# Linear attention: both normalisations of a layer applied by ScalarE as scale and shift, the shifts made by VectorE four tiles at once

**Profiler page.** The page is one execution under the profiler, slowest core; times in us unless marked ns, Lnnn a source line. Parts: engine busy times, 40 slices in busy tenths (PEclk is TensorE's granted clock), DMA queues, the critical chain, the costliest instruction groups (busy, mean ns, idle before and its releaser), DMA issues. The chain is left out here.

```text
span 2637.8 us, 38500 instructions
## 1 busy us (share of the span) xinstructions
PE 2134.2 (81%) x13649; PEld 1315.3 (50%) x13649; DVE 1864.3 (71%) x4667; ACT 1168.1 (44%) x1936; POOL 621.8 (24%) x463
## 2 busy tenths in 40 slices
PE   4788888888769998889997888888882768888746
PEld 2576766666654443454444666666661521111334
DVE  5667777677556555555547777776778989999678
ACT  2444444444235443144442333333330269999622
POOL 3444344443220000100002444343441000000120
PEclk9888988989779999689998999999996879999978
DMA  1110111101015443035441000000000040000000
GB/s 59 34 35 18 36 25 29 35 19 35 19 29 131 124 122 81 1 79 130 122 113 40 21 20 20 20 20 9 20 11 0 4 160 33 24 25 17 19 1 16
DMA packets 75208, 115.68 MB, mean 44 GB/s; under 512 B 27707, under 2 KB 54131, under 8 KB 67059
## 3 DMA queue, kind: packets, MB, share of 16 engines
q1 hardware_dynamic: 75059, 113.72, 16.7%
HBM read 102.68 MB, written 11.01 MB: 43 GB/s over the span
## 5 line engine op out<-in xcount | busy, mean ns | idle before, releaser
L2241 DVE TENSOR_REDUCE qc_mx<-ps 128x1 f32<-128x1024 f32 x256 | 298.9, 1217 | 17.7 <-PE ps L2257 17.6
L2216 ACT ACTIVATE qc_E<-ps,qc_mx 128x1024 f32<-128x1024 f32 x256 | 285.0, 1115 | 28.1 <-DVE qc_mx L2241 27.9
L1098 DVE TENSOR_TENSOR moe_sg<-moe_sg,moe_us 128x512 f32<-128x512 f32 x192 | 132.3, 693 | 222.7 <-ACT moe_us L1195 222.6
L1191 ACT ACTIVATE moe_sg<-ps 128x512 f32<-128x512 f32 x192 | 114.7, 597 | 192.2 <-PE ps L1147 191.9
L2257 PE MATMUL ps<-qa_qs,qa_ks 64*128 64x512 bf16 x512 | 155.7, 392 | 53.4 <-ACT qc_E L2216 44.1
L1147 PE MATMUL ps<-moe_zT,moe_w 128*128 128x512 f32 x384 | 198.4, 598 | 0.0
L1150 PE MATMUL ps<-moe_zT,moe_w 128*128 128x512 f32 x384 | 197.4, 596 | 0.0
L1157 PE MATMUL ps<-moe_sg,moe_w 128*128 128x512 f32 x384 | 192.1, 592 | 0.0
L2266 PE MATMUL ps<-qc_E,qc_vz 128*32 128x512 f32 x1024 | 140.9, 625 | 6.6 <-DVE qc_vz L2235 3.8
L833 PE MATMUL ps<-la_h1T,la_W 128*128 128x512 f32 x256 | 123.5, 628 | 23.9 <-ACT la_hid L841 15.8
L2257 PEld LDWEIGHTS ps<-qa_qs,qa_ks 64*128 64x128 bf16 x512 | 28.1, 95 | 226.3 <-ACT qc_E L2216 210.6
(11 more groups left out here) (407 smaller groups left out, 4671.2 us busy)
## 6 DMA issues: line engine op xcount, KB each, us to landing
moe_cb<-moe_rows SPq DMA_DIRECT2D x30, 768.0 KB, 5.7
gdn_Ab<-gdn_blocks SPq DMA_DIRECT2D x16, 1024.0 KB
moe_cb<-moe_rows SPq DMA_DIRECT2D x32, 512.0 KB, 6.5
moe_cb<-moe_rows SPq DMA_DIRECT2D x30, 256.0 KB, 5.8
moe_w<-in_moe_w SPq DMA_DIRECT2D x48, 128.0 KB, 2.1
la_W<-in_la_W SPq DMA_DIRECT2D x16, 256.0 KB, 2.9
qa_qs<-qk_rows SPq DMA_DIRECT2D x8, 512.0 KB, 3.9
qa_ks<-qk_rows SPq DMA_DIRECT2D x8, 512.0 KB, 4.8
```

What stands on the lines that cost most here:

```text
L1098: e.tensor_tensor(sg[:, r, :], sg[:, r, :], us[:, r, :], ALU.mult).then_inc(s["au"], 1)
L1191: e.activation(sg[:, r, :], ps[:, 2 * m % 4, :], ACT.Silu).then_inc(s["silu"], 1)
L2216: e.activation(E[:, t % 3, h, :], slot(u), ACT.Exp, bias=mx[:, u % 8:u % 8 + 1], accum_out=zs[:, u % 8:u % 8 + 1]).then_inc(s["drained"], 1)
L2241: e.tensor_reduce(mx[:, u % 8:u % 8 + 1], slot(u), AX, ALU.max, negate=True).then_inc(s["mx"], 1)
```

**Timings so far.**

| what | value |
|---|---|
| time, median of 3 runs | 2637.58 us (2636.67 to 2640.05) |
| the profiled execution's own time | 2639.61 us |
| its span | 2637.8 us |
| busy over the span: TensorE, VectorE, ScalarE, GpSimd | 81%, 71%, 44%, 24% |
| first transposition of the first layer starts | 1417.3 us |
| last application of the second normalisation starts | 1991.0 us |
| VectorE applying the first normalisation, 128 tiles | 58.6 us, mean 520 ns, least 333 ns |
| VectorE applying the second, 128 tiles | 49.9 us, mean 452 ns, least 334 ns |

**Reference program.**

```python
def layer(h, p):
    q = _phi((h @ wq + bq_).reshape(b, s, H, DH))
    k = _phi((h @ wk + bk_).reshape(b, s, H, DH))
    v = (h @ wv + bv_).reshape(b, s, H, DH)
    kv = jnp.einsum('bshd,bshm->bhdm', k, v)
    z = 1.0 / (jnp.einsum('bshd,bhd->bsh', q, k.sum(axis=1)) + 1e-06)
    att = jnp.einsum('bshd,bhdm,bsh->bshm', q, kv, z).reshape(b, s, d)
    h = h + att @ wo + bo_
    h = _ln(h, g1_, be1_)          # (x - m) * rsqrt(v + 1e-05) * g + b
    y = jax.nn.gelu(h @ w1 + c1_, approximate=False) @ w2 + c2_
    return (_ln(h + y, g2_, be2_), None)
```

**Modification.** VectorE no longer applies the normalisations inside the layers. For each group it makes four shifts, minus mean times the power, in one instruction (`ln_shift`), and ScalarE applies scale and shift tile by tile (`ln_apply_act`). The places in ScalarE's order are fixed: the first normalisation's groups 0 and 1 ahead of the first take of h1T, groups 2 and 3 ahead of the second and third; the second normalisation's group 0 ahead of the last four gelus, and groups 1 to 3 behind them. The normalisations ahead of the layers and behind them stay on VectorE.

```diff
--- before.py
+++ after.py
@@ -131,6 +131,21 @@
         else:
             e.tensor_scalar(k["dst"][:, t, :], k["src"][:, t, :], k["mv"][:, t, 0:1], r,
                             ALU.subtract, ALU.mult).then_inc(k["out"], 1)
+
+
+def ln_shift(c, e, k, nmr, shift, g, base):
+
+    e.wait_ge(k["rs"], base * NG + g + 1)
+    e.scalar_tensor_tensor(nmr[:, GT * g:GT * g + GT], k["mv"][:, GT * g:GT * g + GT, 0], -1.0,
+                           k["rstd"][:, GT * g:GT * g + GT], ALU.mult, ALU.mult).then_inc(shift, 1)
+
+
+def ln_apply_act(c, e, k, nmr, shift, g, base):
+
+    e.wait_ge(shift, base * NG + g + 1)
+    for t in range(GT * g, GT * g + GT):
+        e.activation(k["dst"][:, t, :], k["src"][:, t, :], ACT.Identity, bias=nmr[:, t:t + 1],
+                     scale=k["rstd"][:, t:t + 1]).then_inc(k["out"], 1)
 
 
 def transpose_group(c, e, src, bank, g):
@@ -1677,7 +1692,8 @@
     s = {n: c.sem("la_" + n) for n in (
         "wA", "wB", "wF", "ones", "prepA", "prepB", "tr", "hT", "g0", "base1", "q", "q1", "qe", "qf",
         "kvp", "kv1", "ke", "kf", "s", "KV", "num", "den", "rec", "at", "tra", "att", "wo", "y1",
-        "tr2", "h1T", "g1", "base2", "f0", "f1", "f2", "f3", "f4")}
+        "tr2", "h1T", "g1", "base2", "f0", "f1", "f2", "f3", "f4", "shA", "shB")}
+    nmrA, nmrB = sb("nmrA", [P, NT]), sb("nmrB", [P, NT])
     ps = c.ps
     NA, NB = 8, 5
 
@@ -1838,10 +1854,10 @@
                 ln_stats(c, e, lna, 0, l)
                 divide(3)
                 for g in range(1, NG):
-                    ln_apply(c, e, lna, g - 1, l)
+                    ln_shift(c, e, lna, nmrA, s["shA"], g - 1, l)
                     add1(e, l, g)
                     ln_stats(c, e, lna, g, l)
-                ln_apply(c, e, lna, NG - 1, l)
+                ln_shift(c, e, lna, nmrA, s["shA"], NG - 1, l)
                 for g in range(NG):
                     e.wait_ge(mlp["down"], l * NG + g + 1)
                     e.wait_ge(s["base2"], l * NG + g + 1)
@@ -1849,8 +1865,8 @@
                     e.wait_ge(mlp["out"], l * NG + g + 3)
                     ln_stats(c, e, lnb, g, l)
                     if g:
-                        ln_apply(c, e, lnb, g - 1, l)
-                ln_apply(c, e, lnb, NG - 1, l)
+                        ln_shift(c, e, lnb, nmrB, s["shB"], g - 1, l)
+                ln_shift(c, e, lnb, nmrB, s["shB"], NG - 1, l)
 
             e.wait_ge(s["wF"], 16)
             e.wait_ge(lnb["out"], NT * NL1 + NT)
@@ -2026,13 +2042,21 @@
                     e.wait_ge(s["tra"], n + g + 1)
                     e.activation(attT[:, g * 512:(g + 1) * 512], ps[:, 6 + g % 2, :], ACT.Copy).then_inc(s["att"], 1)
                 e.wait_ge(s["wB"], l * 64 + 64)
+                ln_apply_act(c, e, lna, nmrA, s["shA"], 0, l)
+                ln_apply_act(c, e, lna, nmrA, s["shA"], 1, l)
                 for g in range(NG):
+                    if g >= 1 and g + 1 < NG:
+                        ln_apply_act(c, e, lna, nmrA, s["shA"], g + 1, l)
                     e.wait_ge(s["tr2"], n + g + 1)
                     e.activation(h1T[:, g * 512:(g + 1) * 512], ps[:, 6 + g % 2, :], ACT.Identity,
                                  bias=colB[:, 1:2], scale=colB[:, 0:1]).then_inc(s["h1T"], 1)
                     if g:
                         mlp_act(c, e, mlp, g - 1, n + g - 1)
+                    if g == NG - 1:
+                        ln_apply_act(c, e, lnb, nmrB, s["shB"], 0, l)
                 mlp_act(c, e, mlp, NG - 1, n + NG - 1)
+                for g in range(1, NG):
+                    ln_apply_act(c, e, lnb, nmrB, s["shB"], g, l)
 
 
 HB, DH = 16, 8
```

**Effect.** Run time went up by 2.4%.

The changed kernel took 2701.22 us (median of 4 runs, 2695.54 to 2701.62) against 2637.12 us before: 64 us slower, a ratio of 1.024 with an interval of 1.0224 to 1.0256. The forecast was 2668 us, with a range that ended at 2692 us. The profile is that of the shortest of the four executions, 2695.54 us.

The account below looks back on a forecast made before the run. Bound by chains through TensorE, ScalarE and VectorE in turn, once a layer, eight times: 3.3 - 0.4 + 1.0, near 3.9 us a layer, 31 us in eight, giving 2668 us, range 2648 to 2692, 0.89 slower.

Parts of the forecast that it names:

- the later start of the MLP: First normalisation: ScalarE applies groups 0 and 1 before taking h1T, so the take and whole MLP start 3.3 us later a layer.
- four applications on ScalarE: First normalisation: estimated at 1.6 us, from the 290 ns plain 128x128 copy plus the extra for scale and bias.
- slow q, k and v products: Second normalisation: products begin after TensorE has idled, at a clock of 0.50, estimated to cost 1 us more a layer.
- a shift, the applications of two groups, the take of hT and the q product: Second normalisation: ScalarE's chain after the change, near 5.4 us, against 5.75 us for VectorE from first applying to first q.
- the expected gain of 0.4 us: Second normalisation: the new chain on ScalarE was to give back about 0.4 us a layer.
- q, k and v products of two groups: Second normalisation: q and k/v products that lay finished before would begin only after TensorE idled; priced at 1 us for clock.

**Why the prediction was wrong.**

The sense was right, slower, but the loss is 64 us where 31 were forecast, and 2701 us lies outside the range of 2648 to 2692.

The main cause of the measured outcome: ScalarE now has to finish the applications of two groups ahead of the take (its copy of a transposed group out of PSUM) for which TensorE waits. That made the MLP of every layer start 3.3 us later; TensorE, idling longer, then ran its next product at the lower clock, 1.6 us a layer; and between layers a table load that had been hidden came onto the path, 1.28 us a layer. With the first normalisation alone on ScalarE the kernel took 2672.8 us, with the second alone 2661.6 us, with both 2701.2 us, against 2636 to 2637 us with neither.

**Right: the later start of the MLP, 3.3 us a layer.** The prediction argued that ScalarE must apply the first normalisation to groups 0 and 1 before it takes the first group (h1T). That take starts 4.38 us behind the last take of attT (the transposed output of the attention) in the changed kernel, 1.08 us before the change: 3.30 us, 26 us in eight layers. With group 1 applied behind the take of h1T this take starts 2.88 us behind, and the kernel took 2685.1 us: 1.5 us are the application of group 1 in front of it, and the other 1.8 us are that group 0 itself is applied behind the take of attT, and for longer than on VectorE.

**Right: four applications on ScalarE take 1.6 us.** They take 1.63 to 1.65 us; one lasts 479 ns, and VectorE's least was 333 ns. The Trainium skill, page "ScalarE: Activation LUTs", section "What ACT_TABLE_LOAD costs", gives about 186 ns + 0.833 ns a column, 93 ns more for each operand of one value per partition, and an overlap of 93 ns between neighbours. By that an estimate is 479 ns for one application and 1.64 us for four; the trace agrees.

**Wrong: the clock was charged in one place and not in the other.** The prediction put 1.0 us a layer on slow q, k and v products after the longer gap at the turn between two layers, and nothing on the first MLP product, although its own account made TensorE wait there 3.3 us longer. That product takes 5.78 us in the mean against 4.18 us: 1.6 us a layer, 13 us in eight. In the third layer the granted clock was 0.50 under it. It is the clock, and not traffic of ScalarE: with nine useless products in each of the two gaps, all waits of the useful work the same, the product took 3.69 us and the kernel 2686.0 us instead of 2701.2 us. At the turn the slow q product cost 0.95 us (2.08 instead of 1.13 us), near the 1.0 us that was put there.

**Wrong: the table load was left out.** The prediction counted at the turn between layers a shift, the applications of two groups, the take of hT and the q product, near 5.4 us from the shift to VectorE's first addition of the q bias in the next layer. In the third layer it took 7.63 us (1644.11, where the shift of group 2 starts, to 1651.74). The difference of 2.23 us is the slow q product and a table load of 1.28 us, which was hidden in idle time of ScalarE before the change, right behind the gelus, and now comes behind the applications. With a second load and a small instruction put there the turn grew by 1.50 us a layer and the kernel by 13.4 us. So the expected gain of 0.4 us turned into a loss of 1.9 us a layer. The profile before showed this load eight times, ahead of the take of hT.

**Left out too: 0.7 us a layer between the first q bias and the last take of attT.** The prediction said that q, k and v products of two groups would begin later, but priced only their slower clock. The trace shows the 0.7 us wholly ahead of the layer's last q bias, where the trace now has 57 or 58 records of TensorE's products in every layer and before had mostly 44, the others standing ahead of the first q bias. The clock granted there was not lower (0.94 against 0.81 in the mean), so slower products do not explain it. That it is the products themselves, done later, fits these counts, but no run tested it.

The sum as measured, a layer: 3.3 (later take) + 1.6 (slow first product) + 1.28 (table load) + 0.95 (slow q product) - 0.35 (the turn otherwise) + 0.7 (up to the last take of attT) + 0.2 (rest of the MLP) = 7.7 us. The forecast was 3.9 us. Of the 3.8 us between them 1.6 are the first product, 1.28 the table load, 0.7 the stretch up to the last take of attT, and 0.2 the rest of the MLP.

**What stays open.** The stretches at the lower clock move. With the second normalisation alone on ScalarE, one of them made the second group's MLP product 1.7 us longer in every layer, behind a wait of 1.98 us that the kernel before has as well; there, products of the MLP were 1.7 us longer in only four layers of eight. So of the 3.1 us a layer that this kernel lost, 1.9 are the turn, about 1 is that product (all products of the MLP together 0.97 us longer) and 0.3 lie ahead of the last take of attT; why the low clock settles there is not shown.

**What to carry to other kernels.**

Before work is moved to an engine with a low busy share, look at what that engine does at the very points where the work would stand: ScalarE was busy 44% of the span, and yet its take is what TensorE waits for right behind each normalisation. Put the take that others wait for ahead of work that only the next group needs, and list what the idle time that will be filled was hiding, table loads among it. When a change lengthens a gap of TensorE, price the product behind the gap at the slow clock as well as the gap.

**What the runs showed of the hardware.**

A ScalarE instruction with scale and bias from memory takes 479 ns on 128x128, its plain copy out of PSUM 290 ns. Over 512 columns the two forms take 0.77 and 0.60 us, so that by an estimate from these four numbers 128 columns cost about 0.1 us and the rest is there once for each instruction: tile by tile is a costly form on this engine.

The table load cost 1.28 us and nothing more: the take started 1.30 us after the load began, and a second load with its instruction lengthened the turn by 1.50 us. The Trainium skill, page "ScalarE: Activation LUTs", section "What ACT_TABLE_LOAD costs", puts a wait of about 1.38 us for the engine to drain beside the load, 2.66 us in all; here the measurement decides, and no such wait is seen.

Doing useless work on TensorE in gaps of 2.2 and 2.4 us made the kernel 15 us faster: the granted clock stayed at 1.00 and the product behind took 3.69 us instead of 5.1 to 6.2 us. The Trainium skill, page "TensorE: Matmul & The Clock Gate", section "Part 1: The HAM clock gate", says that the clock is set by how busy TensorE has been, at 1.2 or 2.4 GHz; the levels of 0.50 and 1.00 in these windows agree.
